# Bias products with 128 columns from two row halves, and a quarter of layer 1's logits as [token, slot]

## The edit

Bias: the three parts of the gate's bias (and, in further columns, of the down projection's) now lie in rows 0 to 47, those of the up projection's in rows 64 to 111. One product with 128 columns serves both experts of a pair, instead of two with 64 columns each; the gate's product reads the rows from 0, the up projection's the rows from 64. GpSimd splits the parts with masks of its own (part_masks), in seven operations of 768 columns instead of five of 1,280.

Logits: in layer 1 the units of the second half of the slots and the other half of the tokens (groups 2 and 3), a quarter of all, are made as [128 tokens, 512 slots] with the factors exchanged. Their maximum over tokens is taken by VectorE across eight units, turned by TensorE and reduced; the slot's shift and negated maximum are spread as rows (far_rows) and added to the eight units on VectorE ahead of the exponential. The dispatch's last eight steps then need no transposes: ScalarE and VectorE read et. Their sum over tokens is added up by VectorE (far_add), turned and reduced (far_total).

```diff
-BIAS_W = 2 * F + D
-BIAS_K = 112
+BIAS_W = F + D
+BIAS_K = 3 * E
+UP_ROW = 64
...
+def turned_unit(layer, sc, g):
+    return layer == 1 and sc >= HC and g >= OWN_G
+def turned_step(layer, n):
+    return layer == 1 and n >= NT + OWN_G * GT
...
-        if u in half_end:
+        if u in half_end and (layer, half_end.index(u)) != (1, 1):
...
-        if n in (NT - 5, ND - 5):
+        if layer == 1 and n == 4:
+            steps += [("far_turn", layer), ("slot_max", layer, 1)]
+        if layer == 1 and n == 6:
+            steps.append(("far_spread", layer))
+        if layer == 1 and 9 <= n < 9 + 2 * GT:
+            steps.append(("far_shift", layer, n - 9))
+        if layer == 1 and NT + 6 <= n < NT + 5 + 2 * GT:
+            steps.append(("far_add", layer, n - NT - 5))
+        if layer == 1 and n == ND - 3:
+            steps.append(("far_total", layer))
+        if n in (NT - 5, ND - (5 if layer == 0 else 3)):
...
-             15: [("setup_biases", 0, 0)], 16: [("setup_biases", 0, 1)], 17: [("setup_biases", 0, 2)], 18: [("setup_biases", 0, 3)],
-              19: [("set_aside", 0), ("setup_biases", 0, 4)]}
+             15: [("part_masks", 0), ("setup_biases", 0, 0)], 17: [("setup_biases", 0, 1)], 19: [("set_aside", 0), ("setup_biases", 0, 2)]}
...
+    far_acc, far_rows = sb("far_acc", [P, HALF], AT_BC + 4 * KB), sb("far_rows", [P, HALF], AT_BC + 6 * KB)
...
-    BIAS_AT = (0, 64, 96)
+    BIAS_AT = (0, E, 2 * E)
...
-                for name, begin, end in (("bg", 0, F), ("bu", F, 2 * F), ("bd", 2 * F, 2 * F + D)):
-                    sp.dma_start(raw_bias[at:at + E, begin:end], prm[name]).then_inc(bias_loaded, DMA)
+                for name, row, begin, end in (("bg", at, 0, F), ("bu", UP_ROW + at, 0, F), ("bd", at, F, F + D)):
+                    sp.dma_start(raw_bias[row:row + E, begin:end], prm[name]).then_inc(bias_loaded, DMA)
...
         def setup_biases(f, i):
...
-                rows = slice(0, BIAS_K)
+                pool.wait_ge(part_step, 6)
...
-                pool.wait_ge(bias_done, i)
-                rows = slice(BIAS_AT[(i + 1) // 2], BIAS_K)
-            if i % 2:
-                pool.tensor_tensor(raw_bias[rows, :], raw_bias[rows, :], bias_rows[rows, :], ALU.subtract).then_inc(bias_done, 1)
-            else:
-                pool.tensor_scalar(bias_rows[rows, :], raw_bias[rows, :], 1.0, 0.0, ALU.mult, ALU.add).then_inc(bias_done, 1)
+                pool.wait_ge(bias_done, 3 * i)
+                pool.tensor_scalar(drop_bias[:, :], bias_rows[:, :], part_cols[:, 5 + i:6 + i], 0.0, ALU.mult, ALU.add).then_inc(bias_done, 1)
+                pool.wait_ge(bias_done, 3 * i + 1)
+                pool.tensor_tensor(raw_bias[:, :], raw_bias[:, :], drop_bias[:, :], ALU.subtract).then_inc(bias_done, 1)
+                pool.wait_ge(bias_done, 3 * i + 2)
+            pool.tensor_scalar(bias_rows[:, :], raw_bias[:, :], 1.0, 0.0, ALU.mult, ALU.add).then_inc(bias_done, 3 if i == 0 else 1)
...
         def token_max_of(f, u):
...
+            if turned_unit(f, sc, g):
+                d = (g - OWN_G) * GT + sc - HC
+                if d >= 2:
+                    dve.wait_ge(far_step, d - 1)
+                if d:
+                    first = lt[:, OWN_G, HC, :] if d == 1 else far_acc[:, :]
+                    dve.tensor_tensor(far_acc[:, :], first, lt[:, g, sc, :], ALU.max).then_inc(far_step, 1)
+                return
...
         def slot_max(f, h):
...
-            dve.wait_ge(token_max, f * UNITS + HALF_AT[f][h])
+            groups = slice(0, NG)
+            if (f, h) == (1, 1):
+                groups = slice(0, OWN_G + 1)
+                dve.wait_ge(far_turned, 1)
+                dve.tensor_reduce(far_top[:, :], tr_banks[1][:, :].rearrange("p (c t) -> p c t", t=P), AX_X, ALU.max).then_inc(far_step, 1)
+                dve.wait_ge(far_step, FAR_TOP)
+                dve.tensor_tensor(gmax[:, half, OWN_G], far_top[:, :], slot_shift[:, half], ALU.add).then_inc(far_step, 1)
+                dve.wait_ge(far_step, FAR_TOP + 1)
+                dve.wait_ge(token_max, 2 * UNITS - 2 * GT)
+            else:
+                dve.wait_ge(token_max, f * UNITS + HALF_AT[f][h])
...
-            dve.tensor_reduce(neg_max[:, half], gmax[:, half, :], AX_X, ALU.max, negate=True).then_inc(half_max, 1)
+            dve.tensor_reduce(neg_max[:, half], gmax[:, half, groups], AX_X, ALU.max, negate=True).then_inc(half_max, 1)
+            if (f, h) == (1, 1):
+                dve.wait_ge(half_max, half_count(1, 1))
+                dve.tensor_tensor(far_neg[:, :], neg_max[:, half], slot_shift[:, half], ALU.add).then_inc(far_step, 1)
+        def far_shift(f, d):
+            g, c = OWN_G + d // GT, HC + d % GT
+            dve.wait_ge(far_rows_out, 1)
+            dve.tensor_tensor(lt[:, g, c, :], lt[:, g, c, :], far_rows[:, :], ALU.add).then_inc(far_step, 1)
+        def far_add(f, d):
+            e = lambda d: et[(d // GT) % 2][:, d % GT, :]
+            dve.wait_ge(exp_done, 2 * UNITS - 2 * GT + d + 1)
+            if d >= 2:
+                dve.wait_ge(far_step, FAR_SHIFTED + d - 1)
+            dve.tensor_tensor(far_acc[:, :], e(0) if d == 1 else far_acc[:, :], e(d), ALU.add).then_inc(far_step, 1)
+        def far_total(f):
+            dve.wait_ge(far_turned, 3)
+            dve.tensor_reduce(gsum[:, HC:NSC, OWN_G], v_banks[0][:, :].rearrange("p (c t) -> p c t", t=P), AX_X, ALU.add).then_inc(far_step, 1)
         def exp_transpose(f, n):
...
-            dve.tensor_tensor(ep_lo[n % 2][:, :], v_banks[n % 2][:, :], rd(ep_hi[n % 2][:, :]), ALU.subtract).then_inc(e_lo_done, 1)
+            e = et[n // GT % 2][:, n % GT, :] if turned_step(f, n) else v_banks[n % 2][:, :]
+            dve.tensor_tensor(ep_lo[n % 2][:, :], e, rd(ep_hi[n % 2][:, :]), ALU.subtract).then_inc(e_lo_done, 1)
         def slot_sums(f, h):
...
-            dve.tensor_reduce(tsum[:, half], gsum[:, half, :], AX_X, ALU.add).then_inc(tsum_done, 1)
+            groups = slice(0, NG)
+            if (f, h) == (1, 1):
+                groups = slice(0, OWN_G + 1)
+                dve.wait_ge(far_step, FAR_ADDED + 1)
+            dve.tensor_reduce(tsum[:, half], gsum[:, half, groups], AX_X, ALU.add).then_inc(tsum_done, 1)
...
+            if turned_unit(f, sc, g):
+                act.activation(lt[:, g, sc, :], logit_bank(f, u)[:, :], ACT.Copy).then_inc(logit_out, 1)
+                return
...
         def exponential(f, v):
...
+            if turned_unit(f, sc, g):
+                act.wait_ge(far_step, FAR_NEG + (g - OWN_G) * GT + c + 1)
+                act.activation(et[q % 2][:, c, :], lt[:, g, sc, :], ACT.Exp).then_inc(exp_done, 1)
+                return
...
         def exp_transpose(f, n):
...
-            act.wait_ge(e_tr, i + 1)
+            e = v_banks[n % 2][:, :]
+            if turned_step(f, n):
+                e = et[n // GT % 2][:, n % GT, :]
+                act.wait_ge(exp_done, UNITS + n + 1)
+            else:
+                act.wait_ge(e_tr, i + 1)
...
-            act.activation(ep_hi[n % 2][:, :], v_banks[n % 2][:, :], ACT.Copy).then_inc(e_hi_done, 1)
+            act.activation(ep_hi[n % 2][:, :], e, ACT.Copy).then_inc(e_hi_done, 1)
+        def far_spread(f):
+            act.wait_ge(far_turned, 2)
+            act.activation(far_rows[:, :], g_banks[1][:, :], ACT.Copy).then_inc(far_rows_out, 1)
...
         def logits(f, u):
...
+                if turned_unit(f, sc, g):
+                    tile = slice((sc - HC) * P, (sc - HC + 1) * P)
+                    mm = three(logit_bank(f, u)[:, :], xT_hi[:, g, k, tile], xT_lo[:, g, k, tile], emb_hi[:, k, HALF:SL], emb_lo[:, k, HALF:SL],
+                               k == 0, k == KD - 1)
+                    continue
...
         def exp_transpose(f, n):
+            if turned_step(f, n):
+                return
...
+        def far_turn(f):
+            pe.wait_ge(far_step, 2 * GT - 1)
+            pe.wait_ge(xT_lo_done, 2 * KD * NG)
+            for c in range(HC):
+                mm = pe.transpose(tr_banks[1][:, c * P:(c + 1) * P], far_acc[:, c * P:(c + 1) * P], ident[:, :])
+            mm.then_inc(far_turned, 1)
+        def far_spread(f):
+            pe.wait_ge(far_step, FAR_NEG)
+            pe.wait_ge(logit_out, 2 * UNITS)
+            for c in range(HC):
+                mm = pe.transpose(g_banks[1][:, c * P:(c + 1) * P], far_neg[:, c:c + 1].to_broadcast([P, P]), ident[:, :])
+            mm.then_inc(far_turned, 1)
+        def far_total(f):
+            pe.wait_ge(far_step, FAR_ADDED)
+            pe.wait_ge(e_lo_done, ND + NT + OWN_G * GT)
+            for c in range(HC):
+                mm = pe.transpose(v_banks[0][:, c * P:(c + 1) * P], far_acc[:, c * P:(c + 1) * P], ident[:, :])
+            mm.then_inc(far_turned, 1)
         def row_max_of(f, g):
...
+            if (f, g) == (1, 1):
+                pe.wait_ge(far_step, FAR_TOP)
...
         def spread_rows(f, g):
...
+            if (f, g) == (1, 1):
+                pe.wait_ge(far_rows_out, 1)
...
```

(71 more changed lines are left out.)

## What the kernel has to compute

```python
x = _layernorm(x, norm_g, norm_b)
se = _layernorm(slot_embeds, slot_g, slot_b) * scale
logits = jnp.einsum('bnd,esd->bnes', x, se)
dispatch = jax.nn.softmax(logits, axis=1)
combine = jax.nn.softmax(logits.reshape(x.shape[0], x.shape[1], -1), axis=-1)
slots = jnp.einsum('bnd,bnes->besd', x, dispatch)
gate = jax.nn.gelu(jnp.einsum('besd,edf->besf', slots, Wg) + bg[None, :, None, :], approximate=False)
up = jnp.einsum('besd,edf->besf', slots, Wu) + bu[None, :, None, :]
eout = jnp.einsum('besf,efo->beso', gate * up, Wd) + bd[None, :, None, :]
eout = eout.reshape(eout.shape[0], -1, eout.shape[-1])
return jnp.einsum('bns,bso->bno', combine, eout)
```

## The kernel as it stood

| | |
|---|---|
| time, median of 3 runs | 487.28 us (487.18 to 506.48) |
| profiled execution | 487.66 us, span 485.9 us on the slowest core |
| TensorE (PE) busy | 472.0 us, 97% of the span |
| VectorE (DVE) busy | 304.2 us, 63% |
| ScalarE (ACT) busy | 282.7 us, 58% |
| GpSimd (POOL) busy | 145.0 us, 30% |
| TensorE's share of the chain that ended last | 88% |
| transposes of the exponentials (both layers) | 256, 38.8 us busy |
| bias products, gate and up / down | 64, 9.7 us busy / 32, 4.7 us busy |

### Profiler output for the unedited kernel

How to read it: one execution, slowest core, us unless ns; L and a number is a source line. 1 busy time by engine, 2 the same in 40 slices (tenths; PEclk the granted TensorE clock), 3 DMA queues, 4 the chain that set the end, 5 groups by cost and what they waited for, 6 DMA issues and landing times.

```text
span 485.9 us, 7734 instructions; the slowest of 8 cores (484.0 to 485.9 us)
## 1 busy us (share of the span) xinstructions
PE 472.0 (97%) x2863; PEld 364.2 (75%) x2863; DVE 304.2 (63%) x571; ACT 282.7 (58%) x495; POOL 145.0 (30%) x192
## 2 busy tenths in 40 slices
PE   4999999999999999999999999999999999999996
PEld 3877888876666457999888988888788666554696
DVE  3989898753566284796447768766773345644243
ACT  3777685676676343961453545458667868635260
POOL 4214927863333000175002200010475433310000
PEclk9799999999999999999999999999999999999999
DMA  7980408005889995900001100250440378899602
GB/s 195 315 311 0 174 7 254 1 1 175 259 260 267 320 289 186 321 6 1 1 0 45 45 0 1 85 174 1 133 128 1 108 221 250 237 322 298 210 1 87
DMA packets 44153, 69.17 MB, mean 142 GB/s; under 512 B 2236, under 2 KB 26100, under 8 KB 43092
## 3 DMA queue, kind: packets, MB, share of 16 engines
q1 hardware_dynamic: 44096, 68.67, 45.0%
q10 hardware_dynamic: 20, 0.00, 0.0%
HBM read 62.38 MB, written 6.29 MB: 141 GB/s over the span
## 4 chain that ended last, share of the span: by engine, by line
PE 88%; ACT 4%; DVE 3%; DMA 1%; issue 1%; POOL 1%; SPq 0%
PE bank L1251 15%; PE bank L1253 14%; PE bank L1252 14%; PE bank L1418 10%; PE bank L1463 6%; PE bank L1343 5%; PE bank L1482 5%; PE bank L1483 5%; PE bank L1484 5%; PE bank L1447 2%; ACT lt L1167 2%; PE bank L1560 2%; DMA xn<-in_L_attn_x 1%; PE bank L1408 1%; PE bank L1304 1%
## 5 line engine op out<-in xcount | busy, mean ns | idle before, releaser
L693 POOL TENSOR_SCALAR xs_hi<-xn 128x256 fp32r<-128x256 f32 x64 | 40.5, 632 | 115.5 <-PE bank L1253 110.7
L879 DVE TENSOR_TENSOR ep_lo<-bank,ep_hi 128x512 fp32r<-128x512 f32 x64 | 44.0, 688 | 43.2 <-ACT ep_hi L1127 43.1
L1101 ACT ACTIVATE lt<-bank,slot_shift 128x512 f32<-128x512 f32 x64 | 43.9, 689 | 30.5 <-PE bank L1253 30.5
L1418 PE MATMUL bank<-w_gate_up,slots 128*64 128x512 f32 x256 | 58.0, 593 | 0.0
L1251 PE MATMUL bank<-ep_hi,xs_hi 128*128 128x512 f32 x128 | 55.7, 435 | 0.9 <-DVE ep_lo L879 0.3
L1482 PE MATMUL bank<-eo,c_hi 128*128 128x258 f32 x192 | 54.8, 285 | 0.0
L1483 PE MATMUL bank<-eo,c_hi 128*128 128x256 f32 x192 | 54.1, 282 | 0.0
L1484 PE MATMUL bank<-eo,c_lo 128*128 128x258 f32 x192 | 54.0, 281 | 0.0
L1127 ACT ACTIVATE ep_hi<-bank 128x512 fp32r<-128x512 f32 x64 | 38.1, 595 | 24.9 <-PE bank L1343 24.7
L1251 PE MATMUL bank<-xT_hi,emb_hi 128*128 128x512 f32 x128 | 51.5, 402 | 0.7 <-DVE xT_lo L843 0.7
L695 POOL TENSOR_TENSOR xs_lo<-xn,xs_hi 128x256 fp32r<-128x256 f32 x64 | 50.5, 789 | 5.3
(11 more groups left out here) (179 smaller groups left out, 981.3 us busy)
## 6 DMA issues: line engine op xcount, KB each, us to landing
w_gate_up<-in_L_ffn_Wg SPq DMA_DIRECT2D x32, 512.0 KB, 7.4
w_gate_up<-in_L_ffn_Wu SPq DMA_DIRECT2D x32, 512.0 KB, 9.2
w_down<-in_L_ffn_Wd SPq DMA_DIRECT2D x32, 512.0 KB, 10.1
xres<-in_L_attn_x SPq DMA_DIRECT2D x4, 512.0 KB, 11.5
xn<-in_L_attn_x SPq DMA_DIRECT2D x3, 512.0 KB, 9.7
embedding_parts<-emb_hi SPq DMA_DIRECT2D x1, 1024.0 KB, 7.5
embedding_parts<-emb_lo SPq DMA_DIRECT2D x1, 1024.0 KB, 10.1
attention_weight_parts<-new_hi SPq DMA_DIRECT2D x1, 1024.0 KB, 4.4
```

The source lines that it names most:

```text
L879: dve.tensor_tensor(ep_lo[n % 2][:, :], v_banks[n % 2][:, :], rd(ep_hi[n % 2][:, :]), ALU.subtract).then_inc(e_lo_done, 1)
L1101: act.activation(lt[:, g, sc, :], logit_bank(f, u)[:, :], ACT.Identity, bias=slot_shift[:, sc:sc + 1]).then_inc(logit_out, 1)
L1418: mm = pe.matmul(to[j * S:(j + 1) * S, :], slots[:, k, e * S:(e + 1) * S], w_gate_up[GU_PLACE[e]][:, half, k, :], start=False, stop=k == K ...
```

## Measured

Slower: a run takes 1.3% more time than it did.

The changed kernel took 494.15 us (median of 4 runs, 493.17 to 494.59); the ratio to the kernel before (487.18, 487.28 and 488.52 us) is 1.0131, 95% interval 1.0109 to 1.0152, so some 6.4 us slower. Some executions of the kernel before and of some experiments were in a slower state; all ratios here leave them out.

What follows compares the result with a forecast made beforehand. The prediction took TensorE, busy nearly throughout, to bound the kernel, with VectorE almost as full in the second half of layer 1's dispatch. Terms -1.5, +1.6 and +1.4 gave +1.5 us on 487.3: 488.8 us, range 485.0 to 492.0.

Steps and rivals of the forecast that it cites:

- the bias part was to save 1.5 us: Bias products of 16 pairs: overlapping row halves save 3.4 us, more frequent 64/128-column weight changes leave 1.5 us.
- The end of the dispatch was to come 1.6 us later: Layer 1's dispatch end: last addition and sums' reduction, 1.4 us, plus the third group of transposes make it 1.6 us later.
- the 2.9 us of transposes: Layer 1's dispatch, second half: eight steps lose four transposes each, 8 x 0.36 = 2.9 us, not collected as TensorE waits.
- 1.4 us on VectorE: Ahead of the dispatch's last ep_lo: the last addition and the reduction of the sums take 1.4 us more.
- The operations were priced at 0.69 us: VectorE's added work in layer 1: each large operation takes about 0.69 us, like the ep_lo subtraction.
- The start of the dispatch was to lose 1.4 us: Layer 1's dispatch start: two groups of transposes (0.7 us) and the reduction of the maxima (0.7 us) add 1.4 us.
- The strongest way to slower: Whole dispatch paced by VectorE: about 11.7 us added work falls on the end, bias saves nothing: 499 us, chance 0.03.

## Review

### Why the prediction was wrong

The kernel is 1.3% slower for two reasons that add up. The main one is the turned logits in layer 1's dispatch. They alone make the kernel 4.0 us slower (ratio 1.0082): TensorE then waits for ep_lo, the low part of the exponentials that VectorE subtracts (4.9 us in the changed kernel, 0.3 before), because VectorE has more to do there and because the transposes that had covered such waits are gone. Of it, 1.3 us are lost near the dispatch's start, where ep_lo stands behind the reduction of the maxima and two groups of transposes are new, and 2.66 in its second half. Without VectorE's seven additions these 2.66 fall to 0.71 us; how the rest divides between other work on VectorE, late copies on ScalarE and the missing cover stays open. The other reason is the shape of the bias weights: the bias part alone costs 2.5 us (ratio 1.0052).

- The forecast was 488.8 us (485.0 to 492.0), no change by the 2% bound. The kernel stayed within 2%, but at 494.15 us it is above the range and clearly slower.
- The step that failed: the bias part was to save 1.5 us. Two products from row halves could save 3.4 us over the 16 pairs if they ran side by side, and the added changes of weight shape were to leave less than half of that. The first half of this is right: both 48-row products together take 0.39 us, and the gate's products start 0.12 us earlier on average. The second is wrong, and with it the sign of the term: each pair has four more changes of shape at some 0.09 us each, 0.37 us together against 0.21 us of product time saved, and the part costs 2.5 us instead of winning 1.5. That is 4.0 of the 4.9 us by which the slowdown was forecast too small (1.5 instead of 6.4). The 1.5 was a guess, put down with the words that no row prices these changes. The trace of the kernel before does: behind gate and up products with 64 columns, transposes with 128 columns start 0.52 us after the last of them, bias products with 64 columns 0.43 us after it.
- It isn't the number of columns alone. With the bias rows of the change and two products of 64 columns again, the loss stays (ratio 1.0070), and with the rows as before and one product of 128 columns it is larger (1.0092, since no product time is won there). The Trainium skill says in "TensorEngine Tiling (Array Packing)", section "Tiling Modes", that changing the tiling mode drains TensorE, and counts 64 rows and 64 columns each as a mode of its own. The trace agrees: behind a change of rows alone (48 rows, 64 columns) or of columns alone (112 rows, 128 columns), weights and product start within 0.01 us of each other, and the loader had idled for 0.81 us.
- The end of the dispatch was to come 1.6 us later, as TensorE would wait for ep_lo and the 2.9 us of transposes would not be collected. The mechanism is right, the size too small: 2.66 us with the turned logits alone. The forecast's own terms, 1.4 us on VectorE and 0.36 us of new transposes, add up to 1.8 already. The operations were priced at 0.69 us, but an addition took 0.92 us on average and up to 1.21, and the subtraction from et 0.84 in the median. And some of the waits end behind ScalarE's copies, which the forecast didn't count.
- The start of the dispatch was to lose 1.4 us and lost 1.43, for the reason given. That it fits so closely is partly luck: two groups of transposes at 0.44 us and a wait of 0.81 us behind the reduction of the maxima make 1.7 us, and 0.3 that the forecast didn't have came back at the dispatch's first step.
- The strongest way to slower, VectorE's whole added work at 499 us, was too much: in steps 9 to 16 the eight shifts fit beside TensorE's products. It was the right direction.

### What to carry to other kernels

Before small products are merged or split, see which shape class the products beside them have, in rows and in columns: a merged product of another shape can lose more, by weights that are no longer loaded ahead, than the merging saves (here 0.37 against 0.21 us a pair). When work moves from the busiest engine to the next, sum the second engine's line for the steps where it lands, not over the kernel: VectorE is 63% busy on average here and full in the steps that matter. And operations that covered someone else's latency, as the transposes did, bring back less than they took, or nothing, when they are removed.

### What the runs showed of the hardware that was not expected

VectorE's subtraction ep_lo takes the same time whenever one operand lies in PSUM, and mostly more when both lie in SBUF. The view of this tile in the kernel after (duration ns min/median/max):

```profile
L967 DVE TENSOR_TENSOR ep_lo<-bank,ep_hi x56: 676/690/693, 68.8 to 402.0; 128x512 fp32r<-128x512 f32 x56
L967 DVE TENSOR_TENSOR ep_lo<-et,ep_hi x8: 678/840/1100, 404.4 to 432.9; 128x512 fp32r<-128x512 f32 x8
```

The addition of two SBUF operands that took 1.21 us began while GpSimd's xs_lo subtraction ran (415.23 to 416.27 us); GpSimd's operation took 1.04 us there, and 0.73 in other steps. The Trainium skill says in "SBUF — State Buffer", section "SBUF: two separate sides", that a VectorE operation with two SBUF inputs and a GpSimd operation that reads SBUF contend for one port pair and that the later one blocks fully. The trace agrees that they contend. The addition ended 0.55 us after GpSimd's operation, 0.13 us less than the 0.68 us that such an addition takes at its shortest; whether it had been blocked in full can't be told from so little. Exchanging the factors of a quarter of the logits costs TensorE nothing: the kernel is 1.47 us behind at the start of layer 1's logits and 1.45 us at their end.
